# The last six blocks of a second FFN product in three passes from high and low parts, in an adaLN transformer block on eight cores

## The chip, the cores and the metric

One Trainium2 chip, all eight of its cores. Every core runs the same program on its own share of the rows; no data passes between cores. The metric is the device time in microseconds of the slowest core, median of the runs.

## What is computed

One transformer block with adaptive layer norm on x of 2 x 512 x 512, float32:

```python
sa, ca, ga, sb, cb, gb = split(silu(c) @ wmod)          # per batch, 6 x 512
ga, gb = sign(ga) * max(|ga|, 0.25), sign(gb) * max(|gb|, 0.25)
h = layernorm(x) * (1 + ca) + sa
x = x + ga * attention(h, qkv_w, qkv_b, out_w, out_b)   # 32 heads of 16, causal, rotary
h = layernorm(x) * (1 + cb) + sb
x = x + gb * ffn(h)

def ffn(x):                                             # INTER = 1792, blocks of 32
    inter = x @ c1_w.T @ c2_w.T                         # rank 16
    idx = first argmax of inter in each block of 32     # one unit of each block
    h = relu(w1[idx] . x)
    return sum over blocks of h * w2t[idx]
```

The kernel computes all 1792 units, masks all but the chosen one of each block of 32, and multiplies the masked units by all of w2t: "the second FFN product".

## The kernel before

Each core has 128 query rows of one batch (ROWS = 128) and all weights. The program is written engine by engine: each engine has its own list of instructions, run in the order written, and semaphores join the lists. So the order of work on an engine is what its list says; nothing is reordered.

The FFN is the end of the program. INTER is cut into four pieces (PIECES) of 512, 512, 512 and 256 columns, which are 4, 4, 4 and 2 blocks of 128 (MB = 14). The parts that matter here, with their lines:

- TensorE, `units` (line 379 to 381, through `three_passes`): the units of a piece, h times w1. Both operands are split into a high part (rounded to the matmul format fp32r) and a low part (the rest), and each product is made in three passes: low x high, high x low, high x high. A plain f32 matmul is one call in the program and appears as two matmul instructions in the trace.
- TensorE, `block_scores` (line 1568): the rank-16 scores of all pieces, into PSUM banks 4 to 7. They are made behind the first k of the units of piece 0.
- VectorE, for the pieces 0 and 1, then for the pieces 2 and 3, step by step: `block_maxima` (1102, reduces the scores in PSUM), `find_maxima` (1106, compares the scores in PSUM with the maxima), `order_maxima` (1111, found times a descending table, both f16 in SBUF), `find_first` (1115, reduces the result), `mark_first` (1119, compares found with the first maxima, both f16 in SBUF), `mask_units` (1126, units in PSUM times the marks, gives hid). Then the arithmetic of the second gate (1141 to 1146), then y (1150, 1152).
- TensorE, `transpose_units` (1576): transposes hid of a piece into the bank that its scores had. In TensorE's list piece 0 comes behind `units(2, range(0, 3))`, piece 1 behind the rest of `units(2)`, pieces 2 and 3 behind half of the second product.
- ScalarE, `copy_units` (780): copies the transposed units of a piece from PSUM to hid_t. Ahead of these four copies stands r_parts (803), the last thing that ScalarE does before them.
- TensorE, `ffn_sums` (1590): the second product, one f32 matmul of 128 x 256 for each of the 14 blocks and each of two halves of the output columns.
- GpSimd's last task is the low part of w1 (588), SP's last are the loads of w2 and the stores of y.

Other places that the text speaks of: line 1020 is VectorE's share of the low part of w1, line 582 GpSimd's multiplication of out_w by the gate, lines 924 and 931 belong to the rotation of keys and queries, line 1052 to the second layer norm, line 522 to the low part of the qkv weights.

TensorE's list at the end:

```python
units(0, range(0, 1)); block_scores(); units(0, range(1, KB)); units(1)
units(2, range(0, 3)); transpose_units(0); units(2, range(3, KB)); transpose_units(1)
units(3); ffn_sums(0, 0); ffn_sums(0, 1)
ffn_sums(1, 0, range(0, 2)); transpose_units(2); transpose_units(3)
ffn_sums(1, 0, range(2, KB)); ffn_sums(1, 1)
for half in range(2): ffn_sums(2, half); ffn_sums(3, half)
```

Of the kernel before, what the change touches and what calls it, by code (L numbers as in the profile page):

```python
# [7 lines left out]
F32 = mybir.dt.float32  # L8
F32R = mybir.dt.float32r
F16 = mybir.dt.float16  # L10
BF16 = mybir.dt.bfloat16
ALU = mybir.AluOpType
ACT = mybir.ActivationFunctionType
# [3 lines left out]
P = 128  # L17
B, S, E = 2, 512, 512
# [4 lines left out]
ROWS = S // SHARE  # L23
# [3 lines left out]
MB = INTER // P  # L27
# [39 lines left out]

PIECES = [(n, min(BANK, INTER - n)) for n in range(0, INTER, BANK)]
NP = len(PIECES)


def adaln_block(nc, x_keys, x_own, qkv_w, qkv_b, out_w, out_b, c1, c2t, w1t, w2t, c_cols, wmod,
                selectors, rotary, masks, halves, out):
    ctx = ExitStack()
    with ctx:
        def sb(name, shape, dt=F32, on=ctx):
            return on.enter_context(nc.sbuf_tensor(name, shape, dt))

        def sem(name):
            return ctx.enter_context(nc.semaphore(name))  # L80
# [31 lines left out]
        place = ExitStack()  # L112
        c2_raw = sb("c2_raw", [P, INTER], F32, place)
        place.close()
        hid_t = sb("hid_t", [P, MB, ROWS])

        place = ExitStack()
        kt = sb("kt", [P, PAIRS, S], F16, place)
# [11 lines left out]
        place, keys = ExitStack(), ExitStack()  # L130
# [5 lines left out]
        ctx_t = sb("ctx_t", [P, QUADS * P], F32, place)  # L136
        gate_size = ctx_t[:, 0:E]
        place.close()
        keys_and_probs = sb("keys_and_probs", [P, MB * E + 8 * ROWS + 512])

        place = ExitStack()
        wm = sb("wm", [P, 2, KB, E], F32, place)
# [27 lines left out]
        c2_parts = sb("c2_parts", [P, INTER], F32R)  # L170
        r_parts = sb("r_parts", [P, ROWS], F32R)
        sb("rest_of_xk", [P, TB * E - INTER - ROWS])
        w1, w1_lo, w2 = {}, {}, {}

        def w1_piece(n):

# [3 lines left out]
            w1_lo[n] = sb(f"w1_lo_{n}", [P, KB, PIECES[n][1]], F32R)  # L180

        def w2_piece(n):
            w2[n] = sb(f"w2_{n}", [P, PIECES[n][1] // P, E])

        for n in (2, 0, 1):
            w1_piece(n)
        w2_piece(1)
        w2_piece(2)
        ow = sb("ow", [P, KB, E])
        w2_piece(0)  # L190
        ct = sb("ct", [P, KB, ROWS])
        x2 = sb("x2", [P, E])
# [10 lines left out]
        ps = ctx.enter_context(nc.psum_tensor("ps", [P, 8, BANK], F32))  # L203
# [20 lines left out]
        BANKS_H, BANKS_IN, BANKS_Y = [0, 1, 2, 3], [4, 5, 6, 7], [0, 1]  # L224
# [13 lines left out]
        DVE_W1 = [(0, 0), (0, 1), (0, 2), (1, 0), (1, 2), (2, 0)]  # L238
        POOL_W1 = [(n, k) for n in range(NP) for k in range(KB) if (n, k) not in DVE_W1]

# [27 lines left out]
        s_ow = sem("out_w_loaded")  # L268
        s_w1 = [sem(f"w1_loaded{n}") for n in range(NP)]
        s_w2 = [sem(f"w2_loaded{n}") for n in range(NP)]  # L270
        s_dve = sem("vector_chain")
# [74 lines left out]
        s_hid = sem("units_masked")  # L346
        s_ht = sem("units_transposed")
        s_hc = sem("units_copied")
        s_y = sem("ffn_summed")
        s_fin = sem("output_ready")  # L350
        s_out = sem("output_stored")
# [125 lines left out]
        def _(pool):  # L477
# [108 lines left out]
            for n, k in POOL_W1:  # L586
                pool.wait_ge(s_w1h, KB * n + k + 1)
                pool.tensor_tensor(w1_lo[n][:, k, :], w1[n][:, k, :], w1_hi(n, k).bitcast(F32), ALU.subtract  # L588
                                   ).then_inc(s_w1l_pool, 1)

        @block.scalar
        def _(act):
            act.preload_act_table_set("natural_log_exp_and_others")
# [24 lines left out]
            def copy_mod_row(t):  # L618

                cols = SLOT_COLS[t]  # L620
                act.wait_ge(s_mod, SUMMED.index(t) + 1)
                if t in LAST_ROW_IN_SLOT:
                    act.wait_ge(s_modsum, LAST_ROW_IN_SLOT[t] + 1)
                act.activation(modrow[:, MOD_SLOTS[t], cols], ps[:, BANKS_MOD[t], 0:cols.stop - cols.start], ACT.Copy
                               ).then_inc(s_modrow, 1)
# [118 lines left out]
            def w1_high(i):  # L744


                n, k = divmod(i, KB)
                at, cols = PIECES[n]
                act.wait_ge(s_w1[n], 16)
                act.activation(w1_hi(n, k), w1[n][:, k, :], ACT.Copy).then_inc(s_w1h, 1)  # L750
# [25 lines left out]
            def copy_units(n):  # L776
                at, cols = PIECES[n]
                act.wait_ge(s_ht, n + 1)
                m0, m1 = at // P, (at + cols) // P
                act.activation(hid_t[:, m0:m1, :], ps[:, BANKS_IN[n], 0:cols].rearrange("p (m q) -> p m q", q=ROWS), ACT.Copy  # L780
                               ).then_inc(s_hc, 1)

            w1_high(4)
# [5 lines left out]
            copy_mod_row(STEPS[GB])  # L789
            for i in range(13, KB * NP):  # L790
                w1_high(i)
# [9 lines left out]
                act.activation(h2_hi[:, ks, :], h2t[:, ks, :], ACT.Copy).then_inc(s_h2h, 1)  # L801
            act.wait_ge(s_r, 1)
            act.activation(r_parts[:, :], ps[:, BANK_R, 0:ROWS], ACT.Copy).then_inc(s_rh, 1)
            for n in range(NP):
                copy_units(n)

        @block.vector
        def _(dve):
            chain = [0]

            def link(ins):

                chain[0] += 1
                ins.then_inc(s_dve, 1)
                dve.wait_ge(s_dve, chain[0])
# [312 lines left out]

            for pair in (range(0, 2), range(2, NP)):
                for n in pair:  # L1130
# [13 lines left out]
            dve.tensor_tensor(g, g, second_gate_sign[:, :], ALU.mult).then_inc(s_dve, 1)  # L1144
            dve.wait_ge(s_dve, chain[0])
            link(dve.scalar_tensor_tensor(out=g, in0=g, scalar=0.25, in1=second_gate_sign[:, :], op0=ALU.max, op1=ALU.mult))
            for half in range(2):
                cols = slice(half * E // 2, (half + 1) * E // 2)
                dve.wait_ge(s_y, half + 1)
                link(dve.scalar_tensor_tensor(out=y[:, cols], in0=ps[:, BANKS_Y[half], 0:E // 2], scalar=2.0, in1=gate_bc[:, 1, cols],  # L1150
                                              op0=ALU.mult, op1=ALU.mult))
                dve.tensor_tensor(y[:, cols], y[:, cols], x2[:, cols], ALU.add).then_inc(s_fin, 1)

        @block.tensor
        def _(pe):
# [372 lines left out]
            for half in range(2):  # L1528
# [4 lines left out]
                for k in range(half * KB // 2, (half + 1) * KB // 2):  # L1533
                    mm = pe.transpose(ps[:, BANKS_LN2[half], k * P:(k + 1) * P], xn2[:, k * P:(k + 1) * P], identf)
# [7 lines left out]
            for k in range(KB):  # L1542
                mm = pe.matmul(ps[:, BANK_R, 0:ROWS], c1_rep[:, k, :, :].rearrange("p n r -> p (n r)"), h2t[:, k, :],
                               start=k == 0, stop=k == KB - 1)
# [34 lines left out]
            def ffn_sums(n, half, blocks=range(KB)):  # L1579

                at, cols = PIECES[n]
                m0 = at // P
                pe.wait_ge(s_hc, n + 1)
                pe.wait_ge(s_w2[n], 16)
                if n == 0:

                    pe.wait_ge(s_hid, half + 1)
                c0, c1 = half * E // 2, (half + 1) * E // 2
                for m in range(m0 + blocks.start, m0 + min(blocks.stop, cols // P)):
                    mm = pe.matmul(ps[:, BANKS_Y[half], 0:E // 2], hid_t[:, m, :], w2[n][:, m - m0, c0:c1], start=m == 0, stop=m == MB - 1,  # L1590
                                   skip_group_check=True)
                if n == NP - 1:
                    mm.then_inc(s_y, 1)
# [8 lines left out]
            transpose_units(1)  # L1602
            units(3)
            ffn_sums(0, 0)
            ffn_sums(0, 1)

            ffn_sums(1, 0, range(0, 2))
            transpose_units(2)
            transpose_units(3)
# [76 lines left out]
```

## Time and profile before

| | |
|---|---|
| median of 3 runs | 119.63 us (119.51 to 120.83) |
| the profiled execution's own time | 120.52 us |
| span of its slowest core (core 3) | 118.7 us |
| TensorE matmul busy | 111.8 us, 94% of the span |
| TensorE weight load busy | 82.1 us, 69% |
| VectorE busy | 83.5 us, 70% |
| GpSimd busy | 71.0 us, 60% |
| ScalarE busy | 68.4 us, 58% |

The span runs from a core's first instruction to its last; the time of an execution has what lies around it too. All times in rows are microseconds from the span's start on core 3. PE is TensorE's matmul, PEld its weight load (it overlaps the matmuls), DVE is VectorE, ACT is ScalarE, POOL is GpSimd. A row of the timeline has start, duration, engine, line, operation, output and inputs by the program's names (numbers are dropped from names, so w is w1 or w2, w_lo a piece's low part), shapes and how many instructions were merged into the row; in a bracket is how long the engine had been idle and what released it. The start of one instruction to the start of the next can be less than the duration, since an engine takes up the next one while the last drains.

### The profile page before, as it was taken

The numbers are of one execution on the slowest core, as the hardware profiler recorded it, in microseconds if no ns is written. First come the engines' busy times: TensorE is split into PE (matmuls) and PEld (weight loads), VectorE is DVE, ScalarE is ACT, GpSimd is POOL, SyncE is SP. The second block draws the span as 40 slices with busy tenths as digits, with TensorE's granted clock in tenths as the row PEclk, the third lists the DMA queues.
The fourth block names the chain that finished last, engine by engine and source line by source line (L and its number), as shares of the span: only waits on it lengthen the run. The fifth ranks groups of instructions, "written<-read, shape, count | busy, mean of one in ns | idle before, by whom it ended". The sixth has DMA issues, their size and how long they took to land.

```text
span 118.7 us, 2382 instructions; the slowest of 8 cores (115.8 to 118.7 us)
## 1 busy us (share of the span) xinstructions
PE 111.8 (94%) x879; PEld 82.1 (69%) x879; DVE 83.5 (70%) x197; ACT 68.4 (58%) x121; POOL 71.0 (60%) x64
## 2 busy tenths in 40 slices
PE   6999999999999999989999988989998999999990
PEld 2435666778888887756555656877484888988870
DVE  2887339999549640799877865898797999970032
ACT  5527575927879797776799999992554001202000
POOL 8995426597998894408899999999980000000000
PEclk9999999998888888999999999999999999999999
DMA  3999999999999999992394958788000000000011
GB/s 88 177 288 307 347 335 305 259 273 269 240 337 191 287 386 347 297 315 112 73 254 105 245 167 208 170 281 270 22 0 0 0 0 0 6 0 0 0 44 44
DMA packets 13783, 20.92 MB, mean 176 GB/s; under 512 B 2070, under 2 KB 5398, under 8 KB 13772
## 3 DMA queue, kind: packets, MB, share of 16 engines
q1 hardware_dynamic: 13616, 20.63, 61.3%
q8 instruction: 7, 0.11, 0.4%
q10 hardware_dynamic: 156, 0.14, 0.4%
q14 instruction: 4, 0.03, 0.1%
HBM read 20.51 MB, written 0.26 MB: 175 GB/s over the span
## 4 chain that ended last, share of the span: by engine, by line
PE 73%; ACT 12%; DVE 9%; issue 4%; DVEq 0%; ACTq 0%
PE ps L379 11%; PE ps L381 10%; PE ps L380 10%; PE ps L1590 10%; PE ps L1263 9%; ACT probs L736 5%; PE ps L1244 3%; PE ps L1161 3%; ACT qt L727 2%; DVE w_lo L1020 2%; ACT c_parts L713 2%; PE ps L1280 2%; PE ps L1347 1%; PE ps L1442 1%; PE ps L1184 1%
## 5 line engine op out<-in xcount | busy, mean ns | idle before, releaser
L522 POOL TENSOR_TENSOR wq_lo<-wq_raw,wq_hi 128x512 fp32r<-128x512 f32 x10 | 14.5, 1455 | 8.1 <-ACT wq_hi L638 8.1
L379 PE MATMUL ps<-wq_hi,h_lo 128*128 128x512 f32 x36 | 16.5, 458 | 0.1
L381 PE MATMUL ps<-wq_hi,h_hi 128*128 128x512 f32 x36 | 15.1, 418 | 0.0
L380 PE MATMUL ps<-wq_lo,h_hi 128*128 128x512 f32 x36 | 15.1, 418 | 0.0
L1263 PE MATMUL ps<-twos 128*128 128x128 f32 (+2 forms) x40 | 14.0, 500 | 1.1 <-DVE twos L818 1.1
L1263 PEld LDWEIGHTS ps<-twos 128*128 128x128 f32 x40 | 7.2, 218 | 8.1 <-issue 7.0
L1590 PE MATMUL ps<-w,hid_t 128*128 128x256 f32 x56 | 12.4, 379 | 0.0
L1590 PEld LDWEIGHTS ps<-w,hid_t 128*128 128x128 f32 x56 | 10.5, 190 | 1.3
L736 ACT ACTIVATE probs<-ps 128x512 f32<-128x512 f32 (+1 forms) x16 | 11.0, 706 | 0.5 <-PE ps L1386 0.3
L977 DVE CUSTOM_DVE_ANT_0 masked<-ps,mask_late 128x512 bf16<-128x512 f32 x16 | 10.7, 689 | 0.6 <-PE ps L1347 0.5
L537 POOL TENSOR_TENSOR wm<-wm 128x512 f32<-128x512 f32 x5 | 7.1, 1424 | 6.7 <-ACT wm L633 6.4
L780 ACT ACTIVATE hid_t<-ps 128x512 f32<-128x512 f32 (+1 forms) x4 | 2.1, 543 | 14.9 <-PE ps L1576 14.9
L588 POOL TENSOR_TENSOR w_lo<-w,w_hi_later 128x512 fp32r<-128x512 f32 (+1 forms) x9 | 10.0, 1135 | 0.1
L1347 PE MATMUL ps<-kt,qt 128*128 128x512 f16 (+1 forms) x32 | 9.7, 330 | 0.3 <-DVE max_cols L977 0.3
L379 PEld LDWEIGHTS ps<-wq_hi,h_lo 128*128 128x128 f32 x36 | 7.9, 218 | 1.8 <-issue 0.9
L381 PEld LDWEIGHTS ps<-wq_hi,h_hi 128*128 128x128 f32 x36 | 7.8, 218 | 1.4
L690 ACT ACTIVATE kt<-ps 128x1024 f16<-128x1024 f16 x8 | 7.8, 1021 | 1.3 <-PE ps L1244 1.3
L380 PEld LDWEIGHTS ps<-wq_lo,h_hi 128*128 128x128 f32 x36 | 7.9, 218 | 0.8
L638 ACT ACTIVATE wq_hi<-wq_raw 128x512 fp32r<-128x512 f32 x12 | 6.8, 617 | 2.3 <-DMA wq_raw<-in_qkv_w 2.3
L977 DVE CUSTOM_DVE_ANT_0 masked<-ps,mask_early 128x256 bf16<-128x256 f32 x16 | 6.2, 421 | 2.4 <-PE ps L1347 2.3
L1374 PE MATMUL ps<-qt,kt 128*128 128x256 f16 (+3 forms) x64 | 7.0, 233 | 0.9 <-ACT qt L727 0.6
L528 POOL TENSOR_TENSOR rot<-rot 128x512 f32<-128x512 f32 x5 | 7.3, 1458 | 0.7 <-DVE rot L924 0.7
(158 smaller groups left out, 262.2 us busy)
## 6 DMA issues: line engine op xcount, KB each, us to landing
wm<-in_wmod SPq DMA_DIRECT2D x4, 1024.0 KB, 9.7
w<-in_w1t SPq DMA_DIRECT2D x3, 1024.0 KB, 8.7
w<-in_w2t SPq DMA_DIRECT2D x3, 1024.0 KB, 7.2
wm<-in_wmod SPq DMA_DIRECT2D x4, 512.0 KB, 9.1
wq_raw<-in_qkv_w SPq DMA_DIRECT2D x2, 1024.0 KB, 12.1
xk<-in_x_keys SPq DMA_DIRECT2D x4, 256.0 KB, 4.8
wq_raw<-in_qkv_w SPq DMA_DIRECT2D x4, 256.0 KB, 9.4
ow<-in_out_w SPq DMA_DIRECT2D x1, 1024.0 KB, 11.1
```

The costliest lines, as they stand in the source:

```text
L379: eng.matmul(out_ap, l_lo, r_hi, start=k == 0, stop=False, skip_group_check=True)
L380: eng.matmul(out_ap, l_hi, r_lo, start=False, stop=False, skip_group_check=True)
L381: mm = eng.matmul(out_ap, l_hi, r_hi, start=False, stop=k == len(lhs) - 1, skip_group_check=True)
L522: pool.tensor_tensor(wq_lo[:, n, k, :], wq_raw[:, n, k, :], wq_hi[:, n, k, :].bitcast(F32), ALU.subtract).then_inc(s_wql_pool, 1)
L528: pool.tensor_tensor(rot[:, u % 2, :, :], rot[:, u % 2, :, :], rot2[:, u % 2, :, :], ALU.add).then_inc(s_rope, 1)
L588: pool.tensor_tensor(w1_lo[n][:, k, :], w1[n][:, k, :], w1_hi(n, k).bitcast(F32), ALU.subtract).then_inc(s_w1l_pool, 1)
L690: act.activation(kt[:, pairs, j * P:(j + 1) * P], ps16[BANKS_T[f"k{j}"][half]][:, :].rearrange("p (a s) -> p a s", s=P), ACT.Copy).then_in ...
L736: act.activation(probs[:, g % 2, cols], src, ACT.Exp).then_inc(s_e, 1)
L977: dve.tensor_tensor_reduce(masked[:, w % 4, 0:keys], ps[:, BANKS_A[w], COLS_A[w]], mask[:, :], 1.0, LOWEST, ALU.add, ALU.max, max_cols[:, ...
L1263: pe.matmul(ps[:, bank, 0:wide * P], twos[:, :], twos[:, :].unsqueeze(1).to_broadcast([P, wide, P]), start=True, stop=True)
L1347: pe.matmul(ps[:, BANKS_A[w], COLS_A[w]], qt2[:, pair, queries, :, :].rearrange("p u h q -> p (u h q)"), kt[:, pair, 0:S if late else S // ...
L1590: mm = pe.matmul(ps[:, BANKS_Y[half], 0:E // 2], hid_t[:, m, :], w2[n][:, m - m0, c0:c1], start=m == 0, stop=m == MB - 1, skip_group_check ...
```

## The change

The pieces 2 and 3 (six of the fourteen blocks) of the second product are made in three passes instead of one f32 matmul. For that:

- ScalarE makes the high part of these six blocks of w2 (w2_hi), one copy per block, in its list behind r_parts and ahead of the copies of the units.
- GpSimd makes the low part (w2_lo), one subtraction per block, each behind its high part, as the last thing in its list.
- ScalarE's copy of the transposed units of the pieces 2 and 3 goes to hid_hi (fp32r) instead of hid_t, and VectorE makes the low part, hid_lo, from PSUM and hid_hi, behind the arithmetic of the second gate.
- TensorE waits for the low parts, and has three matmuls of 128 x 256 per block and half where it had one call in f32.
- The memory of the new tiles is taken from tiles that are dead by then; w2_lo lies behind w2 of the same piece.

```diff
+LATE_PIECES = [2, 3]
+LATE_M0 = PIECES[LATE_PIECES[0]][0] // P
+LATE_MB = MB - LATE_M0
...
@@ block.gpsimd
+            for n in LATE_PIECES:
+                m0 = PIECES[n][0] // P
+                for m in range(PIECES[n][1] // P):
+                    i = m0 - LATE_M0 + m
+                    pool.wait_ge(s_w2h, i + 1)
+                    pool.tensor_tensor(w2_lo[n][:, m, :], w2[n][:, m, :], w2_hi[:, i, :].bitcast(F32), ALU.subtract
+                                       ).then_inc(s_w2l, 1)
...
@@ block.scalar, copy_units
-                act.activation(hid_t[:, m0:m1, :], ps[:, BANKS_IN[n], 0:cols].rearrange("p (m q) -> p m q", q=ROWS), ACT.Copy
+                dst = hid_t[:, m0:m1, :] if n not in LATE_PIECES else hid_hi[:, m0 - LATE_M0:m1 - LATE_M0, :]
+                act.activation(dst, ps[:, BANKS_IN[n], 0:cols].rearrange("p (m q) -> p m q", q=ROWS), ACT.Copy
                                ).then_inc(s_hc, 1)
...
             act.activation(r_parts[:, :], ps[:, BANK_R, 0:ROWS], ACT.Copy).then_inc(s_rh, 1)
+            for n in LATE_PIECES:
+                m0 = PIECES[n][0] // P - LATE_M0
+                act.wait_ge(s_w2[n], 16)
+                for m in range(PIECES[n][1] // P):
+                    act.activation(w2_hi[:, m0 + m, :], w2[n][:, m, :], ACT.Copy).then_inc(s_w2h, 1)
             for n in range(NP):
                 copy_units(n)
...
@@ block.vector, behind the gate arithmetic
+            for n in LATE_PIECES:
+                at, cols = PIECES[n]
+                ms = slice(at // P - LATE_M0, (at + cols) // P - LATE_M0)
+                dve.wait_ge(s_hc, n + 1)
+                dve.tensor_tensor(hid_lo[:, ms, :], ps[:, BANKS_IN[n], 0:cols].rearrange("p (m q) -> p m q", q=ROWS),
+                                  hid_hi[:, ms, :].bitcast(F32), ALU.subtract).then_inc(s_hl, 1)
...
@@ block.tensor, ffn_sums
+                    if n in LATE_PIECES:
+                        i = m - LATE_M0
+                        if m == m0:
+                            pe.wait_ge(s_hl, n - LATE_PIECES[0] + 1)
+                        pe.wait_ge(s_w2l, i + 1)
+                        out_ap, high, low = ps[:, BANKS_Y[half], 0:E // 2], w2_hi[:, i, c0:c1], w2_lo[n][:, m - m0, c0:c1]
+                        pe.matmul(out_ap, hid_lo[:, i, :], high, start=False, stop=False, skip_group_check=True)
+                        pe.matmul(out_ap, hid_hi[:, i, :], low, start=False, stop=False, skip_group_check=True)
+                        mm = pe.matmul(out_ap, hid_hi[:, i, :], high, start=False, stop=m == MB - 1, skip_group_check=True)
+                        continue
```

## Rows read from the trace of the kernel before

**Rows 1.** The page, chain that ended last, shares of the span by engine.

```profile
PE 73%; ACT 12%; DVE 9%; issue 4%; DVEq 0%; ACTq 0%
```

**Rows 2.** The same chain in order of time: start, us, what.

```profile
101.44 0.12 PE ps L379
...
102.88 4.32 PE ps L1590 x20
...
107.85 7.79 PE ps L1590 x36
```

**Rows 3.** Timeline of the end, all engines: start, us, engine, line, operation.

```profile
99.48 0.58 PEld L1576 LDWEIGHTS ps<-selectors_sb,hid 128*128 128x128 f32 x4
...
106.82 0.79 PEld L1576 LDWEIGHTS ps<-selectors_sb,hid 128*128 128x128 f32 x6
...
107.67 0.87 ACT L780 ACTIVATE hid_t<-ps 128x512 f32<-128x512 f32 x2 [5.59 <-PE ps L1576]
...
113.14 0.42 DVE L1150 SCALAR_TENSOR_TENSOR y<-ps,gate_bc 128x256 f32<-128x256 f32 x1 [6.82 <-PE ps L1590]
...
115.66 0.42 DVE L1150 SCALAR_TENSOR_TENSOR y<-ps,gate_bc 128x256 f32<-128x256 f32 x1 [1.64 <-PE ps L1590]
```

**Rows 4.** ScalarE: its timeline around the stretch; line 638, ns min/median/max.

```profile
91.28 0.28 ACT L803 ACTIVATE r_parts<-ps 128x128 fp32r<-128x128 f32 x1 [0.82 <-PE ps L1543]
100.34 0.60 ACT L780 ACTIVATE hid_t<-ps 128x512 f32<-128x512 f32 x1 [8.79 <-PE ps L1576]
...
L638 ACT ACTIVATE wq_hi<-wq_raw x12: 612/614/635, 13.0 to 28.5; 128x512 fp32r<-128x512 f32 x12
```

**Rows 5.** VectorE's timeline from 91.9 to 105.6, in the order of its list.

```profile
91.90 0.69 DVE L875 COPY gate_bc<-ps 128x512 f32<-128x512 f32 x1
...
95.03 0.75 DVE L1111 TENSOR_TENSOR at_max<-at_max,halves_sb 128x512 f16<-128x512 f16 x2
...
96.88 1.28 DVE L1119 TENSOR_TENSOR marks<-at_max,blk_first 128x512 f16<-128x512 f16 x2
...
98.08 0.68 DVE L1126 SCALAR_TENSOR_TENSOR hid<-ps,marks 128x512 f32<-128x512 f32 x1
...
104.13 0.41 DVE L1126 SCALAR_TENSOR_TENSOR hid<-ps,marks 128x256 f32<-128x256 f32 x1
...
104.91 0.69 DVE L1144 TENSOR_TENSOR gate_bc<-gate_bc,second_gate_sign 128x512 f32<-128x512 f32 x1
```

**Rows 6.** Timelines of GpSimd and of VectorE, 72 to 78, single instructions.

```profile
72.45 1.28 POOL L582 TENSOR_TENSOR ow<-ow,gate_bc 128x512 f32<-128x512 f32 x1
...
73.06 1.22 DVE L1020 TENSOR_TENSOR w_lo<-w,w_hi_first 128x512 fp32r<-128x512 f32 x1
...
73.69 1.73 POOL L582 TENSOR_TENSOR ow<-ow,gate_bc 128x512 f32<-128x512 f32 x1
...
75.39 1.73 POOL L582 TENSOR_TENSOR ow<-ow,gate_bc 128x512 f32<-128x512 f32 x1
...
75.89 1.77 DVE L1020 TENSOR_TENSOR w_lo<-w,w_hi_first 128x512 fp32r<-128x512 f32 x1
```

**Rows 7.** The same two engines at 28 and at 84, other forms.

```profile
27.61 1.30 POOL L522 TENSOR_TENSOR wq_lo<-wq_raw,wq_hi 128x512 fp32r<-128x512 f32 x1 [0.63 <-ACT wq_hi L638]
...
28.05 0.68 DVE L924 TENSOR_TENSOR rot<-ps,rotary_sb 128x512 f32<-128x512 f32 x1
...
84.40 0.40 DVE L1052 BATCH_NORM_STATS2 stats<-x 128x6 f32<-128x256 f32 x1
```

**Rows 8.** The same two engines at 34 to 36: VectorE with an f16 input.

```profile
34.32 1.27 POOL L528 TENSOR_TENSOR rot<-rot 128x512 f32<-128x512 f32 x1
...
34.87 1.28 DVE L931 TENSOR_TENSOR kc<-rot,kc 128x512 f16<-128x512 f32 x1 [1.52 <-ACT kc L683]
```

**Rows 9.** By stretches: us, busy PE, PEld, DVE, ACT, POOL; PEclk; DMA share, GB/s.

```profile
90.00:95.00 5.00, 4.89 (x25) 3.92 (x26) 4.12 (x9) 0.70 (x2) 0.00 (x0) 1.00 0.00 0
...
117.00:118.00 1.00, 0.00 (x0) 0.00 (x0) 0.00 (x0) 0.00 (x0) 0.00 (x0) 1.00 0.38 131
```

More of the change, by code:

```diff
@@ L114, in adaln_block @@
         place.close()
-        hid_t = sb("hid_t", [P, MB, ROWS])
+        hid_t = sb("hid_t", [P, MB - LATE_MB, ROWS])
+        sb("rest_of_c2", [P, LATE_MB * ROWS])
         place = ExitStack()
@@ L138, in adaln_block @@
         place.close()
-        keys_and_probs = sb("keys_and_probs", [P, MB * E + 8 * ROWS + 512])
+        w2_hi = sb("w2_hi", [P, LATE_MB, E], F32R)
+        hid_hi = sb("hid_hi", [P, LATE_MB, ROWS], F32R)
+        hid_lo = sb("hid_lo", [P, LATE_MB, ROWS], F32R)
+        sb("rest_of_keys_and_probs", [P, MB * E + 8 * ROWS + 512 - LATE_MB * (E + 2 * ROWS)])
         place = ExitStack()
@@ L172, in adaln_block @@
         sb("rest_of_xk", [P, TB * E - INTER - ROWS])
-        w1, w1_lo, w2 = {}, {}, {}
+        w1, w1_lo, w2, w2_lo = {}, {}, {}, {}
         def w1_piece(n):
@@ L182, in w2_piece @@
         def w2_piece(n):
-            w2[n] = sb(f"w2_{n}", [P, PIECES[n][1] // P, E])
+            place = ExitStack()
+            w2[n] = sb(f"w2_{n}", [P, PIECES[n][1] // P, E], F32, place)
+            place.close()
+            w2_lo[n] = sb(f"w2_lo_{n}", [P, PIECES[n][1] // P, E], F32R)
         for n in (2, 0, 1):
@@ L348, in adaln_block @@
         s_hc = sem("units_copied")
+        s_w2h = sem("w2_hi")
+        s_w2l = sem("w2_lo")
+        s_hl = sem("units_low")
         s_y = sem("ffn_summed")
```

## The prediction

> **What bounds the kernel now.** I read the profiled execution first as a whole, then its end. The chain that ended last goes through TensorE for 73% of the span and through ScalarE for only 12% [rows 1], and the part of it that the change touches is TensorE alone: in order of time it runs through the three-pass products of the units, 20 and then 36 matmul instructions of line 1590 (between them six transposes of line 1576), and only then through VectorE's last y [rows 2, 3]. So at the end of this kernel a microsecond saved or lost on TensorE is one of the whole. TensorE is at its full clock there (granted 1.00, the 2.4 GHz level) [rows 9]. While TensorE works on the units, ScalarE and GpSimd have nothing to do: ScalarE is idle from 91.56 to 100.34 [rows 4], GpSimd has nothing at all from 90 on and no transfer runs [rows 9]. VectorE is not idle. It is busy from 91.90 to 104.5 with the search for the maxima [rows 5], and TensorE's first transpose of line 1576 needs its result: hid of piece 0 leaves VectorE at 98.08 + 0.68 = 98.76, and TensorE asks for it at 99.48 [rows 3, 5]. That slack, 0.7 us, is the number to keep in mind. For pieces 2 and 3 hid leaves VectorE at 104.54 and is wanted at 106.82, a slack of 2.3 us [rows 3, 5].
>
> **Change 1, the products themselves.** Pieces 2 and 3 hold six blocks, each used for two halves: 12 products of 256 columns. In f32 each is two matmul instructions (56 instructions for 14 x 2 products). 36 of them take 7.79 us on the chain, 0.216 each [rows 2]; and the second half's 12 separate VectorE's two readings of the sums by 115.66 - 113.14 = 2.52, 0.210 each [rows 3]. With 0.215, 24 instructions cost 5.15 us. In three passes there are 36 instructions; the same form (128x256, high and low parts, weights exchanged each time) stands in the chain at 0.12 apiece, twelve of them from 101.44 to 102.88 [rows 2], so 36 x 0.12 = 4.32 us. Gain 0.83 us, all of it behind 110 us, on the path. Bounds from the two f32 prices: 24 x 0.210 - 4.32 = 0.72 and 24 x 0.216 - 4.32 = 0.86. The waits now set before every block are like those before every k of the units, already inside the 0.12.
>
> **Change 2, the parts that ride along.** High part of w2: six ScalarE copies of 128x512 behind r_parts, so from 91.56; at 0.61 to 0.64 each for this form (twelve of them) [rows 4] they end at about 95.3, five microseconds before ScalarE's next task. Cost nothing; the cover is the idle stretch to 100.34. The transfer it waits for, w2 of piece 2, has landed: nothing moves after 90 [rows 9]. High part of hid: the same ScalarE copy as before, written elsewhere, no cost. Low part of hid: two VectorE subtractions, PSUM and one SBUF tile in, 0.68 and 0.41 by the nearest rows [rows 5], behind the gate arithmetic. They follow ScalarE's copies, whose two together run from 107.67 to 108.54 [rows 3]: low parts ready by about 109.0 and 109.4, and TensorE comes to piece 2 after 12 f32 instructions from 107.6 on (the transposes' end, 106.82 + 0.79 [rows 3]), at 110.2. Slack 1.2 us, and it moves along with TensorE if TensorE is late. Cost nothing. What is queued behind them on VectorE is only y, which waits for TensorE anyway. DMAs are untouched.
>
> **Change 3, the low part of w2 on GpSimd, and what it does to VectorE.** Six GpSimd subtractions of 128x512, the first as soon as the first high block is there: 91.56 + 0.62 gives 92.2. Undisturbed one takes 1.28 and they follow each other every 1.24 (72.45 to 73.69) [rows 6]. 6 x 1.24 = 7.4 us against a need at 110 us looks free. But see what VectorE and GpSimd do to each other in [rows 6]. VectorE's line 1020, both inputs in SBUF, comes at 73.06 in the middle of GpSimd's instruction of 72.45 and takes 1.22, where its sort takes 0.69 with GpSimd silent (line 1144) [rows 5]: it ends at 74.28, which is 0.6 behind the end of GpSimd's. GpSimd's next, begun at 73.69, is the one that waits now and takes 1.73 instead of 1.28. When two of line 1020 stand behind each other, the second comes off worst: begun at 75.89 under GpSimd's of 75.39, it takes 1.77, a whole GpSimd instruction and then its own 0.6. They take turns, one whole instruction at a time. VectorE instructions that have at most one input in SBUF aren't touched: line 924 (PSUM and SBUF) keeps 0.68 at 28.05 beside GpSimd's of 27.61, and line 1052 (one SBUF input, 256 columns) its 0.40 at 84.40, when GpSimd is at work through its list of line 588 [rows 7].
>
> Now look at VectorE's list between 92 and 98.7 [rows 5]. Lines 1102 and 1115 have one input, 1106 and 1126 one in PSUM: untouched. Lines 1111 and 1119, twice each, have both in SBUF (found and the order table; found and the first maxima). I let them take turns with GpSimd: GpSimd 1 to 3 run from 92.2 to 95.91. Line 1111 comes at 95.03, waits to 95.91, runs 0.33 to 96.24; GpSimd's fourth to 97.48; the second 1111 to 97.81; GpSimd's fifth to 99.05, under which both 1115 pass (to 99.01); first 1119 from 99.05 to 99.65; GpSimd's sixth to 100.89; second 1119 to 101.49. Line 1126 so starts at 101.49 instead of 98.08 and hid of piece 0 is ready 0.68 later, at 102.17. As a check: six GpSimd and four VectorE turns in one file are 92.2 + 6 x 1.24 + 2 x 0.33 + 2 x 0.60 = 101.5. TensorE, which asks at 99.48, stands until about 102.2: **2.7 us lost on the path**.
>
> Nothing later adds to it. Piece 1 follows 0.6 behind piece 0, while transposes and three passes take TensorE 1.1. Pieces 2 and 3 leave VectorE 3.4 later, at 108.0, with GpSimd done, and TensorE asks at 106.82 + 2.7 = 109.5.
>
> What the trace of before doesn't show is a VectorE instruction with two f16 inputs beside GpSimd. The nearest row is line 931 (f32 and f16 in, f16 out, 512 columns): 1.28 at 34.87 under GpSimd's of 34.32 [rows 8], against the 0.68 of line 1119 alone. Lower bound: the f16 forms aren't stopped and TensorE loses nothing. Upper bound: the file above with another 0.6, if each of GpSimd's six also loses 0.1 to its wait: 3.3 lost. I take the file, as 931's row is nearest. The Trainium skill, SBUF — State Buffer, "Who interferes with whom", says that a VectorE instruction with two SBUF inputs contends with a GpSimd instruction that reads SBUF, whichever begins first keeping the shared ports for its whole length, and that tensor_reduce never does. Rows 6 and 7 agree for f32; by the page's rule the f16 forms are stopped too, and the sum would be the one I take; no run here has shown that yet.
>
> **The sum.** +2.7 - 0.83 = +1.9 us. The profiled execution has a span of 118.7 and took 120.52, 0.9 above the median of the three runs, 119.63. The difference lies wholly in a stretch at full clock, so I add it to either: span 120.6, and 119.63 + 1.9 = **121.5 us**.
>
> **The rivals.**
> - *No collision (not slower).* The two-input f16 instructions pass beside GpSimd. Then only the 0.83 remains: 118.8. For it: no row with two f16 inputs. Against it: line 931. It decides if the four lose under 0.7 us together. Chance 0.08.
> - *Half a collision.* Line 1111 (two in 0.75, where two of 1119 take 1.28 for as many columns [rows 5]) passes, line 1119 takes turns. Then 1119 comes at 96.88, waits for GpSimd's fourth until 97.16, then a whole one: the second ends at 99.6, hid is ready at 100.3, 0.8 lost, 0.83 gained: 119.6. Looser turns, with GpSimd beginning earlier or VectorE let in first, fall between this and the forecast. Together 0.16.
> - *The clock falls while TensorE stands.* After its last matmul TensorE idles from 115.6 on with the granted clock at 1.00 up to 118 [rows 9], so 2.7 us of rest, too, should leave it. If it fell all the same, and the work that took from 99.48 to 102.72 ran at 1.2 GHz, that is 3.2 more: 124.7. The Trainium skill, TensorE: Matmul & The Clock Gate, "What's actually happening", has the clock halved after an idle stretch; whether this one is enough would decide between 121.5 and 124.7. Chance 0.04.
> - *The low part of hid comes late.* It needs more than 1.2 us of delay behind ScalarE's copies, and VectorE is empty then; subtractions of twice their length would be 1.1 later and still cost nothing, and 1 us beyond that would give 122.5. Chance 0.02.
>
> **How the numbers follow.** The forecast (120.9 to 122.2: the file longer or shorter by up to 0.6, the gain 0.72 to 0.86) has 0.70. The range leaves out the case without collision and the clock's: 119.4 to 122.6. A run of this kernel can tell a change from none at about 1%, here 1.2 us. Slower by more than that: 0.70 and 0.04 from the clock, 0.74; within it: 0.24, which holds the case at 118.8 (0.7% below) and the half collision; faster: no case reaches 118.4, I leave 0.02.
>
> **What would show it.** VectorE's lines 1111 and 1119 of the first pair at up to 1.3 to 1.8 us instead of 0.41 and 0.68, the second of each pair above all, while 1102, 1106, 1115, 1126 keep 0.68; six GpSimd instructions between 92.2 and 101, some at 1.5 to 1.9; TensorE idle for 2.7 us before the first transpose of line 1576, released by VectorE's hid; the clock at 1.00 behind it; 36 three-pass matmuls at 0.12; the low parts done over 1 us before TensorE wants them. The forecast is wrong if 1111 and 1119 keep their length or if GpSimd begins so late that its subtractions miss them.

## The result and the profile after: slower by 2 to 3%

The changed kernel takes 122.31 us (median of four), the kernel before 119.58 in the same series: ratio 1.0198, 95% interval 1.0106 to 1.029. Measured once more on another chip, it was 122.56 against 119.40, ratio 1.0315 (1.0235 to 1.0394). The forecast was 121.5 with a range of 119.4 to 122.6. One of the four executions, 127.95 us, fell in a slower state in which two cores of one die had a mean clock of 0.85; the medians hold it, while ratios and intervals come from the executions in the usual state alone and so aren't the quotients of the medians.

| | before | after |
|---|---|---|
| median | 119.58 us | 122.31 us |
| the profiled execution's own time | 120.52 | 122.14 |
| span of its slowest core | 118.7 (core 3) | 120.4 (core 0) |
| TensorE matmul busy | 111.8 | 109.5 |
| VectorE busy | 83.5 | 87.6 |
| GpSimd busy | 71.0 | 79.9 |
| ScalarE busy | 68.4 | 71.0 |

The stages before the FFN ran earlier in this execution (VectorE comes to its first two-input f16 instruction at 93.83 instead of 95.03). In the profile of before the granted clock of core 3 averaged 0.91 from 20 to 30 us and 0.82 from 30 to 50; in this one, on core 0, it was 1.00 there. So the spans and the busy times of the two profiles aren't to be compared. What can be compared is the way from VectorE's first two-input f16 instruction to its last reading of the sums.

VectorE's timeline of the changed kernel, slowest core, the answer to [rows 5] (line 1138 was 1111, 1146 was 1119, 1153 was 1126, 1183 was 1150):

```profile
93.83 2.65 DVE L1138 TENSOR_TENSOR at_max<-at_max,halves_sb 128x512 f16<-128x512 f16 x2
96.41 1.27 DVE L1142 TENSOR_REDUCE blk_first<-at_max 128x16 f16<-128x512 f16 x2
97.59 2.36 DVE L1146 TENSOR_TENSOR marks<-at_max,blk_first 128x512 f16<-128x512 f16 x2
99.87 1.27 DVE L1153 SCALAR_TENSOR_TENSOR hid<-ps,marks 128x512 f32<-128x512 f32 x2
...
102.93 0.61 DVE L1138 TENSOR_TENSOR at_max<-at_max,halves_sb 128x512 f16<-128x512 f16 x2
...
104.38 1.02 DVE L1146 TENSOR_TENSOR marks<-at_max,blk_first 128x512 f16<-128x512 f16 x2
...
110.90 1.02 DVE L1178 TENSOR_TENSOR hid_lo<-ps,hid_hi 128x512 fp32r<-128x512 f32 x2 [2.78 <-ACT hid_hi L802]
...
117.32 0.42 DVE L1183 SCALAR_TENSOR_TENSOR y<-ps,gate_bc 128x256 f32<-128x256 f32 x1 [1.27 <-PE ps L1631]
```

The pair of line 1138 takes 2.65 us where it took 0.75, the pair of 1146 takes 2.36 where it took 1.28: 3.0 us more. Everything between them keeps its length to 0.01, and so does the second round of both lines at 102.93 and 104.38, when GpSimd is silent. GpSimd's timeline, with single instructions inside the two pairs:

```profile
90.95 8.45 POOL L609 TENSOR_TENSOR w_lo<-w,w_hi 128x512 fp32r<-128x512 f32 x6 [3.33 <-ACT w_hi L830]
...
93.48 1.30 POOL L609 TENSOR_TENSOR w_lo<-w,w_hi 128x512 fp32r<-128x512 f32 x1
94.72 1.48 POOL L609 TENSOR_TENSOR w_lo<-w,w_hi 128x512 fp32r<-128x512 f32 x1
...
97.59 1.81 POOL L609 TENSOR_TENSOR w_lo<-w,w_hi 128x512 fp32r<-128x512 f32 x1
```

and VectorE's single instructions beside them:

```profile
93.83 1.22 DVE L1138 TENSOR_TENSOR at_max<-at_max,halves_sb 128x512 f16<-128x512 f16 x1
94.98 1.50 DVE L1138 TENSOR_TENSOR at_max<-at_max,halves_sb 128x512 f16<-128x512 f16 x1
...
97.59 0.68 DVE L1146 TENSOR_TENSOR marks<-at_max,blk_first 128x512 f16<-128x512 f16 x1
98.19 1.76 DVE L1146 TENSOR_TENSOR marks<-at_max,blk_first 128x512 f16<-128x512 f16 x1
```

The turns can be read off. GpSimd's instruction of 93.48 ends at 94.78, VectorE's first 1138 then runs and ends at 95.05; GpSimd's of 94.72 waits for that (1.48 instead of 1.30); VectorE's second 1138 waits for GpSimd's end at 96.20 and ends at 96.48. At 97.59 both begin at once: VectorE goes first and keeps 0.68, GpSimd takes 1.81, and VectorE's second 1146 sits through it, 1.76.

TensorE's timeline around the first transposes (line 1609 was 1576), slowest core:

```profile
98.28 0.39 PE L394 MATMUL ps<-w_hi_later,h_hi 128*128 128x512 f32 x1
100.61 0.74 PE L1609 MATMUL ps<-selectors_sb,hid 128*128 128x128 f32 x4 [1.94 <-DVE hid L1153]
```

Before, the transposes followed the last product without a gap; TensorE's timeline of the kernel before has the first of them at 99.71:

```profile
99.71 0.27 PE L1576 MATMUL ps<-selectors_sb,hid 128*128 128x128 f32 x1
```

Now TensorE stands for 1.94 us, released by VectorE's hid. From VectorE's first two-input instruction to the first transpose it is 100.61 - 93.83 = 6.78, where it was 99.71 - 95.03 = 4.68: 2.10 us more. And this is the same core's busy time and granted clock by the microsecond (columns: the stretch and its length; busy PE, PEld, DVE, ACT, POOL; then PEclk, DMA share, GB/s), the answer to [rows 9]:

```profile
99.00:100.00 1.00, 0.00 (x0) 0.00 (x0) 1.00 (x2) 0.00 (x0) 0.40 (x1) 1.00 0.00 0
100.00:101.00 1.00, 0.39 (x4) 0.40 (x5) 1.00 (x2) 0.00 (x0) 0.00 (x0) 1.00 0.00 0
101.00:102.00 1.00, 1.00 (x5) 0.82 (x4) 1.00 (x3) 0.60 (x1) 0.00 (x0) 0.52 0.00 0
102.00:103.00 1.00, 1.00 (x5) 0.80 (x4) 1.00 (x4) 0.00 (x0) 0.00 (x0) 0.50 0.00 0
103.00:104.00 1.00, 1.00 (x7) 1.00 (x6) 1.00 (x4) 0.47 (x1) 0.00 (x0) 0.50 0.00 0
104.00:105.00 1.00, 1.00 (x8) 1.00 (x8) 1.00 (x4) 0.12 (x1) 0.00 (x0) 0.77 0.00 0
```

Behind the idle stretch the clock falls to the 1.2 GHz level at about 101.0 and comes back between 104 and 105. What is missing from 1.00 in these rows adds up to 0.48 + 0.50 + 0.50 + 0.23 = 1.7 us of work. Only some cores show this. Core 0 has a span of 120.4 us and a mean clock of 0.986, core 1 has 118.6 and 1.000. Core 3 is like core 0, with 119.5 us and 0.986; the other five are like core 1, 118.1 to 118.8 at 1.000. Core 1 stands as long (1.96 us) and keeps the clock; its two marks on VectorE's timeline:

```profile
93.61 2.64 DVE L1138 TENSOR_TENSOR at_max<-at_max,halves_sb 128x512 f16<-128x512 f16 x2
...
115.50 0.42 DVE L1183 SCALAR_TENSOR_TENSOR y<-ps,gate_bc 128x256 f32<-128x256 f32 x1 [1.27 <-PE ps L1631]
```

From the first two-input instruction to the last reading of the sums: before 115.66 - 95.03 = 20.63 [rows 3, 5]; core 1 115.50 - 93.61 = 21.89, 1.26 more; core 0 117.32 - 93.83 = 23.49, 2.86 more. The difference between the two cores, 1.60, goes with the clock, and the 1.7 us missing in the rows above agrees with it.

Last, the products themselves, from the chain in order of time (answer to [rows 2]); 36 entries of 0.12 follow the 12 of line 1633:

```profile
110.38 2.59 PE ps L1633 x12
112.97 0.12 PE ps L1629
...
117.17 0.13 PE ps L1631
```

112.97 to 117.30 is 4.33 us for what cost 7.79 - 2.59 = 5.20 before [rows 2]: 0.87 gained. The account of the slowest core nearly closes: 2.10 for the stand, 1.60 for the clock, minus 0.87, is 2.83 of the 2.86.

### The profile page after: what moved, and what is told of

It reads as the page before. It is cut to its first block, busy times and chain, and to the rows that moved or that the text cites. A ratio compares the mean times of both kernels' runs of the same rounds, so it can differ in the third digit from the quotient of the medians.

```text
span 120.4 us, 2424 instructions; the slowest of 8 cores (118.1 to 120.4 us)
## 1 busy us (share of the span) xinstructions
PE 109.5 (91%) x891; PEld 80.1 (67%) x891; DVE 87.6 (73%) x199; ACT 71.0 (59%) x127; POOL 79.9 (66%) x70
## 3 DMA queue, kind: packets, MB, share of 16 engines
q1 hardware_dynamic: 13616, 20.63, 61.9%
## 4 chain that ended last, share of the span: by engine, by line
PE 31%; DVE 23%; ACT 19%; DMA 17%; issue 7%; POOL 1%; SPq 1%; DVEq 0%; ACTq 0%
DMA wm<-in_wmod 11%; PE ps L1633 6%; DMA xk<-in_x_keys 5%; ACT probs L757 5%; ACT qt L748 2%; DVE at_max L1138 2%; ACT wm L654 2%; DVE w_lo L1047 2%; PE ps L392 2%; PE ps L1609 2%; PE ps L393 2%; PE ps L1194 2%; PE ps L394 2%; ACT kc L704 2%; ACT c_parts L734 2%
## 5 line engine op out<-in xcount | busy, mean ns | idle before, releaser
L392 PE MATMUL ps<-wq_hi,h_lo 128*128 128x512 f32 x36 | 15.5, 431 | 0.1
L1296 PE MATMUL ps<-twos 128*128 128x128 f32 (+2 forms) x40 | 13.5, 480 | 1.4 <-DVE twos L845 1.1
L394 PE MATMUL ps<-wq_hi,h_hi 128*128 128x512 f32 x36 | 14.2, 393 | 0.0
L393 PE MATMUL ps<-wq_lo,h_hi 128*128 128x512 f32 x36 | 14.1, 391 | 0.0
L609 POOL TENSOR_TENSOR w_lo<-w,w_hi 128x512 fp32r<-128x512 f32 x6 | 8.4, 1445 | 3.3 <-ACT w_hi L830 3.3
L392 PEld LDWEIGHTS ps<-wq_hi,h_lo 128*128 128x128 f32 x36 | 7.3, 202 | 1.7 <-issue 0.9
L394 PEld LDWEIGHTS ps<-wq_hi,h_hi 128*128 128x128 f32 x36 | 7.2, 201 | 1.4
L393 PEld LDWEIGHTS ps<-wq_lo,h_hi 128*128 128x128 f32 x36 | 7.3, 203 | 0.8
L1442 PE MATMUL ps<-probs,v_sb 128*32 128x128 f32 (+3 forms) x256 | 7.1, 238 | 0.3 <-ACT ctx_t L763 0.3
L1633 PE MATMUL ps<-w,hid_t 128*128 128x256 f32 x32 | 7.2, 379 | 0.0
```

The source lines that it names most:

```text
L392: eng.matmul(out_ap, l_lo, r_hi, start=k == 0, stop=False, skip_group_check=True)
L393: eng.matmul(out_ap, l_hi, r_lo, start=False, stop=False, skip_group_check=True)
L394: mm = eng.matmul(out_ap, l_hi, r_hi, start=False, stop=k == len(lhs) - 1, skip_group_check=True)
L609: pool.tensor_tensor(w2_lo[n][:, m, :], w2[n][:, m, :], w2_hi[:, i, :].bitcast(F32), ALU.subtract).then_inc(s_w2l, 1)
L1296: pe.matmul(ps[:, bank, 0:wide * P], twos[:, :], twos[:, :].unsqueeze(1).to_broadcast([P, wide, P]), start=True, stop=True)
```

## Experiments

The theory after the comparison: GpSimd's subtractions and VectorE's two-input instructions exclude one another by whole instructions, the search for the maxima is 3.0 us late for it, TensorE stands for 1.94 us, and on some cores the clock falls because it stood. The rivals: the loss is in the new products, copies or low parts of hid; or any GpSimd work beside VectorE does it; or the fall of the clock has its cause elsewhere.

### Two low parts early, four late

```diff
                     i = m0 - LATE_M0 + m
+                    if i == 2:
+                        pool.wait_ge(s_marks, NP)
                     pool.wait_ge(s_w2h, i + 1)
```

> The changed kernel, but GpSimd makes only its first two low parts at once (they end before VectorE's first two-input f16 instruction) and waits with the other four until VectorE has marked all four pieces. If the loss comes from VectorE and GpSimd taking turns, hid of piece 0 is in time again, TensorE doesn't idle, its clock stays at 1.00 and only the cheaper products remain: 119.6 - 0.87 = 118.7 us, a ratio near 0.993. Rival 1: the low parts that come late now stop TensorE in front of blocks 3 to 6; then it shows idle time released by GpSimd, 0.5 us or more, and the time is 119.2 or above. Rival 2: the three-pass products or the copies cost something themselves; then the time stays above 119.6 with no idle time of TensorE before the first transpose.

Measured: 118.50 us against 119.34, ratio 0.9942 (0.9916 to 0.9968). Repeated on another chip:

> The version with two low parts at once and four behind the marks, on another chip: ratio to before again 0.992 to 0.995, TensorE without idle time before the first transpose.

Measured: 118.52 against 119.34, ratio 0.9935 (0.9912 to 0.9958). VectorE's, GpSimd's and TensorE's timelines of the first of these runs:

```profile
93.85 0.75 DVE L1140 TENSOR_TENSOR at_max<-at_max,halves_sb 128x512 f16<-128x512 f16 x2
...
95.71 1.28 DVE L1148 TENSOR_TENSOR marks<-at_max,blk_first 128x512 f16<-128x512 f16 x2
...
103.29 0.79 DVE L1170 TENSOR_SCALAR second_gate_sign<-gate_bc 128x512 f32<-128x512 f32 x1
104.11 1.64 DVE L1173 TENSOR_TENSOR gate_bc<-gate_bc,second_gate_sign 128x512 f32<-128x512 f32 x1
105.79 1.64 DVE L1175 SCALAR_TENSOR_TENSOR gate_bc<-gate_bc,second_gate_sign 128x512 f32<-128x512 f32 x1
107.47 1.02 DVE L1180 TENSOR_TENSOR hid_lo<-ps,hid_hi 128x512 fp32r<-128x512 f32 x2
```

```profile
90.98 2.55 POOL L611 TENSOR_TENSOR w_lo<-w,w_hi 128x512 fp32r<-128x512 f32 x2 [3.33 <-ACT w_hi L832]
102.52 6.03 POOL L611 TENSOR_TENSOR w_lo<-w,w_hi 128x512 fp32r<-128x512 f32 x4 [8.99 <-DVE marks L1148]
```

```profile
98.27 0.39 PE L394 MATMUL ps<-w_hi_later,h_hi 128*128 128x512 f32 x1
98.50 0.27 PE L1611 MATMUL ps<-selectors_sb,hid 128*128 128x128 f32 x1
```

The search is back at 0.75 and 1.28 and TensorE goes on without a gap. The collision hasn't vanished. It has moved to the arithmetic of the second gate, where two instructions that took 0.69 take 1.64 ([rows 5] has the first), and there nobody waits: the low parts of hid end at 108.49, and TensorE takes the first of them as weights at 108.84, right behind its f32 products. So all of the change but the time of GpSimd's work is worth 0.8 us, as the products' row says (0.87), and the first rival falls. GpSimd did all six subtractions here too, so it is their place in time that costs; whether other GpSimd work at that place would cost the same is tested below.

### All six late

```diff
                     i = m0 - LATE_M0 + m
+                    if i == 0:
+                        pool.wait_ge(s_marks, NP)
                     pool.wait_ge(s_w2h, i + 1)
```

> The changed kernel with all six low parts behind VectorE's marks of all pieces, none early. In the version with two early, GpSimd's four late ones took 6.0 us from 102.5 on; two more at 1.24 end at about 111.0, which is when TensorE wants the sixth (0.36 ahead of VectorE's first y at 111.4). So the collision with the search is gone as well and at most 0.1 to 0.3 us is lost to the sixth: 118.6 to 118.9, ratio 0.994 to 0.997. If two early ones are needed for the gain, TensorE shows 1 us or more of waiting for GpSimd and the time is above 119.3.

Measured: 118.79 against 119.34, ratio 0.995 (0.9919 to 0.9982). GpSimd's and TensorE's timelines:

```profile
102.56 8.53 POOL L611 TENSOR_TENSOR w_lo<-w,w_hi 128x512 fp32r<-128x512 f32 x6 [14.87 <-DVE marks L1148]
```

```profile
110.78 0.28 PE L1633 MATMUL ps<-w_hi,hid_hi 128*128 128x256 f32 x1
111.15 0.39 PE L1631 MATMUL ps<-w_hi,hid_lo 128*128 128x256 f32 x1
```

The sixth low part ends at 111.09, and the matmul that would have begun at 110.90 (0.12 behind the one before it) begins at 111.15: 0.25 us lost, as expected. The intervals of the two versions overlap, so that two early ones are better is what the rows say and not what the times prove.

### GpSimd's work alone

The kernel before with the high copies and the subtractions at the places of the changed kernel; the result goes to memory that nobody reads, and the products stay in f32.

```diff
+                    pool.tensor_tensor(unused_lo[:, i, :], w2[n][:, m, :], w2_hi[:, i, :].bitcast(F32), ALU.subtract
+                                       ).then_inc(s_w2l, 1)
```

> The kernel before, its products in f32 as they were, but with the six high copies on ScalarE and the six subtractions on GpSimd at the same places as in the changed kernel, their result unused. If these collide with VectorE, hid of piece 0 is 3.0 us late, TensorE idles 1.9 to 2.1, and the cores whose clock falls lose 1.6 more: 119.6 + 2.1 + 1.6 = 123.3, 121.7 on cores that keep the clock. Rival, the loss comes from the products or from hid's low part: 119.6.

Measured: 122.59 against 119.34, ratio 1.0272 (1.0225 to 1.0319). VectorE's timeline (lines 1133 and 1141 are the two pairs):

```profile
92.90 2.65 DVE L1133 TENSOR_TENSOR at_max<-at_max,halves_sb 128x512 f16<-128x512 f16 x2
...
96.66 2.36 DVE L1141 TENSOR_TENSOR marks<-at_max,blk_first 128x512 f16<-128x512 f16 x2
```

The same two lengths to the hundredth, with nothing of the products changed: +3.25 us where 3.7 were expected (in one of the four executions the slowest core had kept its clock, 121.84). The loss belongs to this work alone.

### GpSimd writes and doesn't read

The same kernel as in the last experiment, with six memsets of 128 x 1400 in place of the six subtractions, each behind the one before.

```diff
+                    if i:
+                        pool.wait_ge(s_w2l, i)
+                    pool.memset(unused_lo, 0.0).then_inc(s_w2l, 1)
```

> As the run of GpSimd's work alone (kernel before, high parts on ScalarE, products in f32), but GpSimd writes six blocks of 1400 zeros, about 1.25 us each, at the same places instead of the six subtractions, so it reads nothing. If it is GpSimd's reads that VectorE's second input collides with, lines 1111 and 1119 keep their lengths (two in 0.75, two in 1.28) and the time is that of before, 119.3. If any GpSimd instruction on SBUF stops them, hid is again 3 us late and the time 122.6.

Measured: 119.30 against 119.40, ratio 0.9997 (0.9961 to 1.0034). GpSimd and VectorE:

```profile
90.92 8.20 POOL L607 MEMSET unused_lo<- 128x1400 f32 x6 [3.31 <-ACT w_hi L827]
```

```profile
93.81 0.75 DVE L1135 TENSOR_TENSOR at_max<-at_max,halves_sb 128x512 f16<-128x512 f16 x2
...
95.67 1.28 DVE L1143 TENSOR_TENSOR marks<-at_max,blk_first 128x512 f16<-128x512 f16 x2
```

GpSimd is at work through nearly the same stretch (8.20 us instead of 8.45; 1.27 for each memset, with gaps of 0.1 between them) and VectorE doesn't notice: its first two-input instruction, at 93.81, falls inside the memset of 93.69 and takes 0.42. So GpSimd's writing to SBUF doesn't stop these instructions. The subtractions read two tiles and the memsets none, and that reading is the difference that the comparison leaves. The second rival falls. The run also shows that the six high copies on ScalarE, present here too, are free.

### GpSimd's instructions cut in two

```diff
-                    pool.tensor_tensor(w2_lo[n][:, m, :], w2[n][:, m, :], w2_hi[:, i, :].bitcast(F32), ALU.subtract
-                                       ).then_inc(s_w2l, 1)
+                    for cols in HALVES:
+                        ins = pool.tensor_tensor(w2_lo[n][:, m, cols], w2[n][:, m, cols], w2_hi[:, i, cols].bitcast(F32),
+                                                 ALU.subtract)
+                    ins.then_inc(s_w2l, 1)
```

> The changed kernel, GpSimd's six subtractions of 512 columns each cut into two of 256. The work and its data are the same, it only can be interrupted at twice as many places. If VectorE and GpSimd take turns by whole instructions, each wait of VectorE is at most one half (0.65 us): hid of piece 0 is about 1.6 us late instead of 3.0, TensorE idles about 0.5 us, no clock falls, and the time is 119.3 - 0.87 + 0.7 = about 119.2. If they slow each other by sharing bandwidth, the lateness stays at 3.0 and the time at 122.

Measured: 119.31 against 119.40, ratio 0.999 (0.9953 to 1.0026). VectorE's and TensorE's timelines:

```profile
93.87 1.82 DVE L1140 TENSOR_TENSOR at_max<-at_max,halves_sb 128x512 f16<-128x512 f16 x2
...
96.81 1.88 DVE L1148 TENSOR_TENSOR marks<-at_max,blk_first 128x512 f16<-128x512 f16 x2
```

```profile
99.34 0.66 PE L1611 MATMUL ps<-selectors_sb,hid 128*128 128x128 f32 x4 [0.67 <-DVE hid L1155]
```

The same work takes GpSimd longer (9.66 us for twelve), and yet VectorE loses 1.07 + 0.60 = 1.7 us instead of 3.0, and TensorE stands 0.67. Sharing bandwidth would have left the 3.0. Turns by whole instructions fit, and the single instructions above show them directly. With the cut alone the change comes out at no gain and no loss.

### TensorE kept busy while it waits

```diff
             units(2, range(0, 3))
+            keep_warm(4, BANKS_H[3], 2)
             transpose_units(0)
```

> The changed kernel with four f32 matmuls of 128x256 (0.43 us each, 1.7 in all, their result unused) between the units and the first transpose of hid, where TensorE idles for 1.9 us. It still cannot go on before hid of piece 0 is there. If the fall of the clock after that idle time costs 1.6 us on the cores that show it, the slowest core now keeps 1.00 and the time is 119.6 + 1.3 = 120.9. If the clock has nothing to do with it and the whole 2.7 us is the wait, the time stays at 122.3 or rises.

Measured: 120.68 against 119.34, ratio 1.0118 (1.0087 to 1.0149). TensorE's timeline:

```profile
98.09 1.89 PE L1296 MATMUL ps<-twos 128*128 128x256 f32 x8
100.20 0.66 PE L1609 MATMUL ps<-selectors_sb,hid 128*128 128x128 f32 x4 [0.22 <-DVE hid L1153]
```

hid is no earlier. TensorE only does useless work while it waits, and the kernel is 1.9 us faster than the changed one (120.68 against 122.56 on another chip). What remains, +1.34, is near the stand minus the products' gain, the 1.26 of core 1 above. None of 32 cores (four executions of eight) fell below 0.99.

### The kernel before with nothing but a wait, shorter and longer

```diff
             units(2, range(0, 3))
+            pe.wait_ge(s_ordered, 3)
             transpose_units(0)
```

The longer wait has `pe.wait_ge(s_first, 3)` in the same place.

> The kernel before with one wait more: TensorE's first transpose of hid waits until VectorE has ordered the maxima of piece 2, about 2.0 us later than it would begin. No GpSimd work is added. If an idle stretch of 2 us can drop the clock, then as in the changed kernel some cores show 0.50 behind it and are 1.6 us longer than those that don't: slowest core 119.6 + 2.0 + 1.6 = 123.2. If the fall needs something else of the changed kernel, no core falls and the time is 121.6.

Measured: 121.38 against 119.34, ratio 1.0177 (1.015 to 1.0205). No core fell, and the theory's figure of 123.2 failed. The wait came out a little shorter than that of the changed kernel:

```profile
100.78 0.66 PE L1576 MATMUL ps<-selectors_sb,hid 128*128 128x128 f32 x4 [1.78 <-DVE at_max L1111]
```

1.78 idle instead of 1.94. Either these 0.2 us decide, or the fall needs GpSimd's or ScalarE's work. The longer wait shows whether a stand can do it without that work.

> The kernel before, TensorE's first transpose of hid waiting until the first maxima of piece 2 are found: idle 2.4 to 2.5 us instead of the 1.76 of the shorter wait, after which no core's clock fell. If the length of the idle stretch alone decides, cores at 0.986 appear here without any GpSimd work, more of the eight than with 1.9 us, and the slowest core is one of them: 119.3 + 2.7 + 1.6 = 123.6. If GpSimd's or ScalarE's work has to do with the fall, all stay at 1.00 and the time is 122.0.

Measured: 123.77 against 119.40, ratio 1.0379 (1.0317 to 1.0442), as expected of the length alone. TensorE's timeline and the clock on its slowest core:

```profile
101.46 1.11 PE L1576 MATMUL ps<-selectors_sb,hid 128*128 128x128 f32 x4 [2.58 <-DVE blk_first L1115]
```

```profile
101.00:102.00 1.00, 0.54 (x3) 0.55 (x4) 1.00 (x3) 0.00 (x0) 0.00 (x0) 0.72 0.00 0
102.00:103.00 1.00, 1.00 (x5) 0.90 (x4) 0.66 (x2) 0.39 (x1) 0.00 (x0) 0.50 0.00 0
```

No GpSimd and no additional ScalarE work, and the same fall. So a stand alone is enough at 2.58 us. That 1.95 would be enough without GpSimd's work isn't shown; that the fall needs the stand is, as it went away with the stand and GpSimd's work left in place (TensorE kept busy). How often a core showed a mean clock of about 0.986 (0.984 to 0.986), each over four executions of eight cores:

| kernel | TensorE idle before the transposes | cores at 0.986 |
|---|---|---|
| kept busy | 0.22 us | 0 of 32 |
| before, shorter wait | 1.75 to 1.78 | 0 of 32 |
| GpSimd's work alone | 1.93 to 1.97 | 12 of 32 |
| changed kernel, second series | 1.93 to 1.97 | 13 of 32, and one at 0.972 |
| before, longer wait | 2.54 to 2.58 | 17 of 32 |

### The changed kernel once more

> The changed kernel itself, beside the others of this group on one chip. Idle time before the first transpose of hid 1.9 us, some of the eight cores at mean clock 0.986, and the slowest core always one of them: 119.3 + 2.7 = 122.0 to 122.3. It is also the yardstick for the share of cores whose clock falls after 1.9 us.

Measured: 122.56 against 119.40, ratio 1.0315 (1.0235 to 1.0394); in three of its four executions the slowest core was one at 0.986, in the fourth (123.72) it was the one at 0.972.

## Why the prediction was right and where it was not

- **Change 1, the products.** Forecast 5.15 - 4.32 = 0.83, measured 5.20 - 4.33 = 0.87. Right, and the version with four late low parts confirms it as a time (0.84 and 0.82 below the before of its two series).
- **Change 2, what rides along.** High parts, hid's high part and hid's low part at nothing: right. hid_lo took 1.02 for two, done at 111.9, and TensorE's first three-pass matmul at 112.62 didn't wait.
- **Change 3, the collision.** The mechanism, its place and its order were right, down to which lines of the search are touched and which aren't. The open point, whether instructions with two f16 inputs are stopped too, was decided: they are. Two sizes were off. The file of six and four turns was put at 3.4 us of lateness and measured 3.0: a turn of line 1111 costs GpSimd 0.2 and not 0.33 (1.48 against 1.30), and the last pair began at the same instant as GpSimd's sixth. And of that lateness TensorE's slack takes more than the 0.72 that I set against it. I took the time at which TensorE asks for its weights, 99.48, but its first transpose would have begun only at 99.71. Begin to begin, it lost 2.1, not 2.7. The sentence that instructions with at most one input in SBUF aren't touched was too wide as well: in the version with four late low parts line 1170, one input, took 0.79 where it had taken 0.41 (1141 before). It cost nothing, as no such instruction stood in the search.
- **The step that failed: "2.7 us of rest, too, should leave it".** I read the clock of 1.00 after TensorE's last instruction [rows 9] as a sign that an idle stretch of that length leaves the clock alone, and gave the fall 0.04. It was 1.94 us of rest, and it brought the clock down on 2 of 8 cores in the profile and 14 of 32 in the second series. The row of the kernel's end was one core's, and the same trace has the opposite on another. Core 4 of the kernel before, TensorE's last matmuls and the stretches behind them:

```profile
111.80 2.97 PE L1590 MATMUL ps<-w,hid_t 128*128 128x256 f32 x13
```

```profile
116.00:117.00 1.00, 0.00 (x0) 0.00 (x0) 0.00 (x0) 0.00 (x0) 0.00 (x0) 1.00 0.37 127
117.00:118.00 1.00, 0.00 (x0) 0.00 (x0) 0.00 (x0) 0.00 (x0) 0.00 (x0) 0.56 0.02 4
```

TensorE ends at 114.77 there and a mean of 0.56 in that microsecond, with 0.50 as the lower level, puts the fall at about 117.1, 2.3 us later; core 1 of that execution fell about 2.9 us after its last matmul, and core 3, which the prediction read, not at all in 3.1. So the event differs from core to core, and the eight cores of the trace of before were enough to see it. With eight cores and a metric that takes the slowest, a chance of 0.4 per core is near certainty per execution: all eight would keep the clock with 0.6 to the eighth power, 0.02, if they fell independently. The rival's price, 3.2 us, was too high: it let all the work that had taken from 99.48 to 102.72 run at half speed, while the clock was down only from 101.0 to 104.5 and core 0 lost 1.6 against core 1.
- **The sum.** Forecast +1.9, measured +2.73. The stand was put 0.6 too long and the clock's 1.6 was left out; less 0.04 for the products this makes 1.0, and the median lies 0.8 above the forecast, just outside the 120.9 to 122.2 that had 0.70. The two errors worked against each other, and only by that luck the range still held the time: the forecast stand with the clock's 1.6 on top would have been 123.1.
- **The other rivals.** No collision and half a collision both fell by the pair's rows. Late low parts of hid did too. The cause of the loss is settled by five runs (work alone, writing alone, halves, split, all late); that the clock's part hangs on the stand, by two (kept busy, longer wait). Left open are what happens between 1.78 us, where none of 32 fell, and 1.93, and what separates the cores whose clock falls from those whose doesn't after the same idle time: nothing in their records before it differs that I could name.

The Trainium skill, SBUF — State Buffer, "Who interferes with whom", has as rules that a VectorE instruction with two SBUF inputs contends with a GpSimd instruction that reads SBUF and not with one that only writes, that the one that began first blocks the other for its whole length, and that tensor_reduce never contends. By rows of this case all of them hold, for f16 too: 0.75 to 2.65 and 1.28 to 2.36 against a reader, 0.75 and 1.28 against a writer, and line 1142 at 1.27 throughout.

## What to carry to other kernels

An idle engine is not free: before giving GpSimd a task that reads SBUF, list what VectorE does in that stretch and mark the instructions with both inputs in SBUF, since each may wait for a whole GpSimd instruction, as the second of each pair did here; then place the task where that list has slack. That alone turned the loss of 2 to 3% into a gain of about 0.6%. If it can't be moved, cut GpSimd's instructions shorter. And where TensorE has to stand two microseconds on all eight cores, count in that the slowest core will probably have lost its clock as well; matmuls whose result nobody reads gave 1.9 us back here.

## What the runs showed that I had not expected

- The clock of TensorE fell after only 1.95 us of idling on 12 and 14 of 32 cores, on none of 32 after 1.78, and on 17 of 32 after 2.58. On core 0 of the changed kernel it fell when TensorE was already at work again (101.0, with work resumed at 100.61) and cost 1.6 to 1.7 us; on core 4 of the kernel before, at its end, it fell with no work resumed.
- The same mean clock of 0.986 turned up on 3 of 472 cores of the kernel before in the three later series (three more lay lower), and once on 96 cores in each series of the version with four late low parts (executions of 120.12 and 119.97 us). It is rare, but a single core is enough to move an execution by 1.5 us.
- GpSimd's writing of 128x1400 floats beside VectorE's two-input instructions cost neither engine anything: all six memsets took 1.27 us, and VectorE's pairs kept 0.75 and 1.28.
- VectorE's single-input tensor_scalar of line 1141 (0.41 us for 512 columns alone, where its neighbours with two inputs take 0.69) took 0.79 beside GpSimd's subtractions, so having one input doesn't make every instruction safe.
